# Four graph layers on one core: the first layer splits the raw adjacency in pairs of tiles, with the scale on the features

**Profile.** How to read it: one execution, slowest core, us unless ns; L and a number is a source line. 1 busy time by engine, 2 the same in 40 slices (tenths; PEclk the granted TensorE clock), 3 DMA queues, 4 the chain that set the end, 5 groups by cost and what they waited for, 6 DMA issues and landing times.

```text
span 724.6 us, 10577 instructions
## 1 busy us (share of the span) xinstructions
PE 663.5 (92%) x3952; PEld 584.0 (81%) x3952; DVE 604.1 (83%) x1072; ACT 373.4 (52%) x603; POOL 194.2 (27%) x176
## 2 busy tenths in 40 slices
PE   5589899999799999999886979999999999799994
PEld 4479899999799999999864758887887878588883
DVE  3788867989778989999979969899799798876673
ACT  2234334534535656656687589658668425234320
POOL 3753681106003333434285000000000024400000
PEclk9699999999899999999998999999999999899998
DMA  8992004000113131232222222212212163355501
GB/s 296 381 337 81 1 1 161 1 1 1 59 59 117 59 118 66 110 117 102 73 96 88 98 77 87 88 59 89 85 59 88 59 195 117 117 174 175 175 25 34
DMA packets 36482, 74.74 MB, mean 103 GB/s; under 512 B 3024, under 2 KB 9808, under 8 KB 34384
## 3 DMA queue, kind: packets, MB, share of 16 engines
q1 hardware_dynamic: 36432, 74.07, 29.5%
HBM read 71.96 MB, written 2.10 MB: 102 GB/s over the span
## 4 chain that ended last, share of the span: by engine, by line
PE 46%; DVE 26%; issue 5%; ACT 2%; POOL 2%; POOLq 0%; DVEq 0%; ACTq 0%
PE PS L157 13%; PE PS L737 8%; PE PS L1441 8%; PE PS L171 6%; PE PS L708 5%; PE PS L725 3%; DVE EL L1491 2%; DVE EM L1483 2%; DVE Zacc L1555 2%; DVE ring L901 2%; DVE ring L921 2%; PE PS L425 2%; DVE WL L912 2%; DVE stats L185 1%; DVE X L204 1%
## 5 line engine op out<-in xcount | busy, mean ns | idle before, releaser
L198 POOL TENSOR_TENSOR rstd<-rstd,mhalf 128x4 f32<-128x4 f32 x12 | 15.4, 1280 | 335.1 <-DVE rstd L193 335.1
L425 PE MATMUL PS<-UH,MH 128*128 128x256 f32 x256 | 76.1, 297 | 6.0 <-DVE ML L482 6.0
L1152 DVE TENSOR_TENSOR ML<-ring,MH 128x1024 fp32r<-128x1024 f32 x54 | 65.8, 1221 | 18.1 <-ACT MH L1236 17.5
L737 PE MATMUL PS<-UH,WH 128*128 128x256 f32 x256 | 76.2, 298 | 0.8 <-DVE WL L912 0.8
L803 ACT ACTIVATE WH<-PS 128x512 fp32r<-128x512 f32 x64 | 37.8, 593 | 74.9 <-PE PS L725 74.9
L425 PE MATMUL PS<-UH,ML 128*128 128x256 f32 x256 | 74.7, 292 | 0.0
L425 PE MATMUL PS<-UL,MH 128*128 128x256 f32 x256 | 74.6, 292 | 0.0
L737 PE MATMUL PS<-UH,WL 128*128 128x256 f32 x256 | 73.2, 286 | 0.0
L737 PE MATMUL PS<-UL,WH 128*128 128x256 f32 x256 | 73.2, 286 | 0.0
L869 POOL TENSOR_TENSOR row_dots<-X,GW 128x256 f32<-128x256 f32 x64 | 50.6, 821 | 47.5 <-DVE X L946 45.3
L1236 ACT ACTIVATE MH<-ring 128x1024 fp32r<-128x1024 f32 x32 | 33.9, 1060 | 54.5 <-PE PS L1441 45.3
(11 more groups left out here) (190 smaller groups left out, 2016.9 us busy)
## 6 DMA issues: line engine op xcount, KB each, us to landing
ring<-adjT SPq DMA_DIRECT2D x20, 1024.0 KB, 5.1
ring<-adj SPq DMA_DIRECT2D x16, 1024.0 KB, 4.7
ring<-adjT SPq DMA_DIRECT2D x32, 512.0 KB, 3.6
A<-adjT SPq DMA_DIRECT2D x12, 1024.0 KB, 14.3
X<-x SPq DMA_DIRECT2D x4, 512.0 KB, 11.6
out<-X SPq DMA_DIRECT2D x4, 512.0 KB, 5.4
bias<-b SPq DMA_DIRECT2D x3, 128.0 KB, 4.8
A<-W_saT SPq DMA_DIRECT2D x1, 256.0 KB, 3.3
```

Source lines behind the costliest of these rows:

```text
L425: last = pe.matmul(PS[:, 2 * c + i // 2, (i % 2) * D:(i % 2) * D + D], m[:, n % SLOTS0, cols], u[:, t, :], start=False, stop=(t == NT - 1 ...
L737: last = pe.matmul(PS[:, 6 + t % 2, 0:D], w[:, jt, :], u[:, jt, :], start=(jt == 0 and n == 0), stop=(jt == NT - 1 and n == 2))
L1152: eng.tensor_tensor(ML2[:, h % HS, :, :], raw, MH2[:, h % HS, :, :].bitcast(F32), ALU.subtract).then_inc(half_low, 1)
```

**Starting point.**

| | us |
|---|---|
| median of 3 runs | 725.1 (722.75 to 726.36) |
| the profiled execution's own time | 726.43 |
| its span in the trace | 724.6 |
| TensorE matmuls busy | 663.5 (92%) |
| VectorE busy | 604.1 (83%) |
| ScalarE busy | 373.4 (52%) |
| GpSimd busy | 194.2 (27%) |
| mean granted TensorE clock, share of full | 0.961 |

**Reference program.**

```python
def _L0_gnn_ref(x, adj, W, b):
    deg = adj.sum(axis=1)
    dis = (deg + EPS) ** (-0.5)
    a_norm = dis[:, None] * adj * dis[None, :]
    h = a_norm @ x
    return h @ W.T + b

x = _layernorm(x + _L0_gnn_ref(x, adj, L0_gnn_W, L0_gnn_b), axis=-1)
x = _layernorm(x + _L1_gnn_ref(x, adj, ...), axis=-1)
x = _layernorm(x + _L2_gnn_ref(x, adj, adj, ...), axis=-1)
x = _layernorm(x + _L3_gnn_ref(x, adj, ...), axis=-1)
```

**Patch.**

- The adjacency is split unscaled, two tiles of 128 x 512 in one instruction. The high part goes to four slots of pairs, the low part is written over the adjacency itself (`AL` has the addresses of `A`, `AL0` those of `ring`).
- The features are scaled by `dis` instead: the raw `x @ W.T` goes to `XW` (which has the addresses of `UL`), ScalarE writes the high part with the scale, VectorE the low part. All four transforms come ahead of the first product.
- The degrees of chunks 0 and 1 are column sums on VectorE, two tiles in one instruction. Those of chunks 2 and 3 come from the rows of `adj` itself: eight tiles of 128 x 2048 are loaded into two slots, and ScalarE sums each row with a copy and an accumulator. GpSimd keeps the inverse roots and the bias.
- The loads are put in another order, the attention vectors of the third layer come after the first degrees, and the transposes for the second layer come after pairs 28, 30 and 31 of 32, with all their splits behind the last pair's.

```diff
-SLOTS0 = 4
+PAIRS0 = 4
...
+        with ExitStack() as lay:
+            XW = sb(lay, "XW", [P, NT, D])
+            AL0 = sb(lay, "AL0", [P, NT, CW], F32R)
...
+            AL = [AL0] + [sb(lay, f"AL{c}", [P, NT, CW], F32R) for c in range(1, NC)]
...
-            MH = sb(lay, "MH0", [P, SLOTS0, CW], F32R)
-            ML = sb(lay, "ML0", [P, SLOTS0, CW], F32R)
+            MH = sb(lay, "MH0", [P, PAIRS0, 2, CW], F32R)
...
+        pairs0 = [(UJ * q + 2 * i, c) for q, c in order for i in range(UJ // 2)]
+        last_pair = {c: max(n for n, p in enumerate(pairs0) if p[1] == c) for c in range(NC)}
+        first_use = {c: min(n for n, p in enumerate(pairs0) if p[0] >= c * TC) for c in range(NC)}
+
+        turned_after = (28, 30, 31)
+        rows_summed_after = {4: 8, 6: 9, 7: 10, 8: 11, 14: 12, 15: 13, 16: 14, 17: 15}
...
+        def natural_slot(t):
+
+            return A[NC - 1][:, NT - UJ:NT, :] if t % 2 == 0 else ring[:, 0:UJ, :]
+
+        def raw_features(t):
+            return XW[:, t, :]
...
+            def load_natural(t):
+
+                if t % 2:
+                    sp.wait_ge(done0, 2)
+                else:
+                    sp.wait_ge(xw_out, 2 * NC)
+                    sp.wait_ge(wlr_out, 1)
+                if t >= 10:
+                    sp.wait_ge(nat_summed, t - 9)
+                sp.dma_start(natural_slot(t).rearrange("p r n -> p (r n)"), adj_rows[t, :, :])\
+                    .then_inc(nat_loaded[t % 2], 16)
...
+            load_x(0)
+            sp.dma_start(W0T[:, :, :], weight("W0T")).then_inc(w0_loaded, 16)
+            load_unit(0, 0)
+            load_x(1)
+            load_unit(0, 1)
+            load_x(2)
+            load_unit(0, 2)
+            load_unit(0, 3)
+            load_x(3)
...
             for q in range(NU):
                 load_unit(1, q)
-            load_x(2)
-            load_x(3)
-            for q in range(NU):
-                load_unit(2, q)
-            for q in range(NU - 1):
-                load_unit(3, q)
-            sp.wait_ge(wlr_out, 1)
-            sp.wait_ge(xw_out, 2 * NC)
-            load_unit(3, NU - 1)
+            load_natural(8)
             load_all(sp, [(bias0[:, :], T["b0"].partition_broadcast(P)),
                           (GW[:, 2, :], T["Wa"][0, D:2 * D].partition_broadcast(P)),
                           (GW[:, 3, :], T["Wb"][0, D:2 * D].partition_broadcast(P))], w0_loaded)
+            load_unit(2, 0)
+            load_natural(9)
+            load_unit(2, 1)
+            load_natural(10)
+            load_natural(11)
+            load_unit(2, 2)
+            load_unit(2, 3)
+            load_unit(3, 0)
+            load_unit(3, 1)
+            load_unit(3, 2)
+            for t in range(12, NT):
+                load_natural(t)
+            sp.wait_ge(nat_summed, 7)
+            load_unit(3, NU - 1)
...
-            for c in range(NC):
-                for q in range(NU):
-                    add_degrees(pool, c, q, 1, deg_odd)
+            pool.wait_ge(made, 4)
+
+            def inverse_degrees(c):
                 t = slice(TC * c, TC * c + TC)
-                pool.wait_ge(made, 4)
-                pool.wait_ge(deg_read, 2 * c + 2)
+                pool.wait_ge(deg_read, c + 1)
                 pool.tensor_tensor(dis[:, t], dis[:, t], mhalf[:, :], ALU.pow).then_inc(dis_ready, 1)
...
+            inverse_degrees(0)
+            inverse_degrees(1)
+            add_bias(0)
+            inverse_degrees(2)
+            add_bias(1)
+            inverse_degrees(3)
+            add_bias(2)
+            add_bias(3)
...
-                    act.activation(UH[:, t:t + 2, :].rearrange("p t d -> p (t d)"), PS[:, xw_bank(c, p), :],
-                                   ACT.Copy).then_inc(xw_high, 1)
+                    act.activation(XW[:, t:t + 2, :].rearrange("p t d -> p (t d)"),
+                                   PS[:, xw_bank(2 * c + p), :], ACT.Copy).then_inc(xw_copied, 1)
 
             def high(n):
-                t, c = products0[n]
+                t, c = pairs0[n]
                 act.wait_ge(a_loaded[c][t // UJ], 16)
-                act.wait_ge(dis_ready, t // UJ + 1)
-                if n >= SLOTS0:
-                    act.wait_ge(done0, n - SLOTS0 + 1)
...
-                act.activation(MH[:, n % SLOTS0, :], A[c][:, t, :], ACT.Copy,
-                               scale=dis[:, t:t + 1]).then_inc(high0, 1)
+                if n >= PAIRS0:
+                    act.wait_ge(done0, n - PAIRS0 + 1)
+                act.activation(MH[:, n % PAIRS0, :, :], A[c][:, t:t + 2, :], ACT.Copy).then_inc(high0, 1)
+
+            def scale_features(c):
+
+                act.wait_ge(dis_ready, c + 1)
+                act.wait_ge(xw_copied, 2 * c + 2)
+                for t in chunk_tiles(c):
+                    act.activation(UH[:, t, :], raw_features(t), ACT.Copy,
+                                   scale=dis[:, t:t + 1]).then_inc(scaled_high, 1)
+
+            def sum_natural(t):
+
+                act.wait_ge(nat_loaded[t % 2], 16 * ((t - 8) // 2 + 1))
+                row = natural_slot(t).rearrange("p r n -> p (r n)")
+                act.activation(row, row, ACT.Copy, accum_out=deg[:, t:t + 1]).then_inc(nat_summed, 1)
 
             transform(0)
             transform(1)
-            for n in range(len(products0)):
-                for c in (2, 3):
-                    if n == transformed_after[c] + AHEAD:
-                        transform(c)
-                if n - 4 in turned_after[:2]:
-                    for i in range(DK):
-                        job_high(act, DK * turned_after.index(n - 4) + i)
+            transform(2)
+            high(0)
+            high(1)
+            transform(3)
+            scale_features(0)
+            high(2)
+            high(3)
+            for n in range(PAIRS0, len(pairs0)):
                 high(n)
-            for i in range(DK):
-                job_high(act, 2 * DK + i)
+                if n in rows_summed_after:
+                    sum_natural(rows_summed_after[n])
+                for c in range(1, NC):
+                    if n == first_use[c] + 1:
+                        scale_features(c)
+            for n in range(DK * (NC - 1)):
+                job_high(act, n)
 
         @parts.tensor
         def _(pe):
...
             def degrees(c):
 
                 pe.wait_ge(deg_summed, c + 1)
                 if c:
-                    pe.wait_ge(deg_read, 2 * c)
-                else:
                     pe.wait_ge(gw_made, 1)
                 for j in range(TC):
...
-                t, c = products0[n]
-                pe.wait_ge(features0, 4 if n == 0 else t // 2 + 1)
+                t, c = pairs0[n]
                 pe.wait_ge(low0, n + 1)
...
+                for r in range(2):
+                    pe.wait_ge(features0, t + r + 1)
+                    for i in range(TC):
+                        cols = slice(i * P, i * P + P)
+                        mh = MH[:, n % PAIRS0, r, cols]
+                        ml = AL[c][:, t + r, cols]
+                        for k, (m, u) in enumerate(((mh, UH), (mh, UL), (ml, UH))):
+                            last = pe.matmul(PS[:, 2 * c + i // 2, (i % 2) * D:(i % 2) * D + D],
+                                             m, u[:, t + r, :], start=False,
+                                             stop=(t + r == NT - 1 and k == 2 and i % 2 == 1))
                 last.then_inc(done0, 1)
 
+            pe.wait_ge(made, 4)
             pe.wait_ge(w0_loaded, 16)
+            turn_x(0)
             transform(0)
+            turn_x(1)
             transform(1)
+            turn_x(2)
+            transform(2)
+            turn_x(3)
             degrees(0)
+            transform(3)
+            attention_vectors()
             pe.wait_ge(zeros_made, 1)
-            for n in range(len(products0)):
+            pe.wait_ge(features0, 2)
+            for n in range(len(pairs0)):
                 product(n)
+                if n == 2:
+                    degrees(1)
                 if n in turned_after:
                     for i in range(DK):
                         prepare_job(pe, DK * turned_after.index(n) + i)
-                for c in (2, 3):
-                    if n == transformed_after[c]:
-                        transform(c)
-                for c in range(1, NC):
-                    if n == degrees_after[c]:
-                        degrees(c)
 
...
+            def add_degrees(c, q):
+
+                a, t = A[c], UJ * q
+                v.wait_ge(a_loaded[c][q], 16)
+                if q == 0:
+                    if c:
+                        v.wait_ge(deg_out, c)
+                    steps(v.tensor_tensor(TT[:, :, :], a[:, t:t + 2, :], a[:, t + 2:t + 4, :], ALU.add))
+                else:
+                    for i in range(2):
+                        steps.wait()
+                        steps(v.tensor_tensor(TT[:, :, :], TT[:, :, :], a[:, t + 2 * i:t + 2 * i + 2, :], ALU.add))
...
             def degree_columns(c):
+
```

(233 more changed lines are left out.)

16 lines of the change are left out of this document (6 added, 10 removed).

**After the run.** Faster: a run takes 1.1% less time than it did.

The kernel after takes 716.5 us (median of 5 runs, 714.98 to 718.62) where the one before takes 725.1: a ratio of 0.9893, 95% interval 0.9864 to 0.9922. It is faster by 8.6 us, not by 23; 716.5 lies above the range. The profiled execution took 714.98 us, its span is 713.0 us.

The account below looks back on a forecast made before the run. The first layer's 768 product matmuls took 114 us where 87 us would do, held up by waits, transforms and transposes. Terms: 11 + 6 + 9 - 3 = 23 us saved, giving 702 us, range 693 to 713.

Parts of the forecast that it names:

- 8 to 10 us of waits: First layer's products: one subtraction per pair and no degree sums of two chunks on VectorE and GpSimd save 8 to 10 us.
- the start: Ahead of the first layer's products: first split waits only for features, first product at 30 us, 11 us earlier.
- 6 us forecast: First layer's product phase: the transforms of two chunks leave it, saving about 6 us.
- the start's 10 us: Behind the load of columns 0 (some 20 us): summing, inverse root, third transform and scaling take about 10 us more.
- The phase: First layer's products, about 41 to 155 us, 114 us: transforms leaving and fewer waits counted as 6 + 9 us.
- the 8 product matmuls from 50 to 56 us: First layer of the kernel before: only 8 matmuls in that stretch, read as waits for the low part.
- The end: End of the first layer: third chunk's transposes and splits behind the last product hold up the last rows by about 2.5 us.
- the later layers keep their times: Behind the first layer: no change in time forecast, so the whole gain lies in the first layer.

**Why the prediction had the direction right and the size wrong.**

**The main cause of what was gained.** The kernel got faster because GpSimd's degree adds no longer run beside VectorE. While they ran, a VectorE instruction on 512 columns took 1.7 us instead of 0.7 us, VectorE was full, and TensorE did 29 product matmuls in 6 us instead of 52. The kernel before without GpSimd's adds for the last two chunks, and with nothing else changed but the wait for them, took 715.8 us instead of 724.7 us; the kernel after with the column sums of those chunks put back on both engines took 729.9 us instead of 716.5 us, and beside GpSimd's adds the subtraction for a pair of tiles took 2.31 us instead of 1.22 us. So the degrees from whole rows, summed by ScalarE at 1.91 us a tile, carry the gain: without them the rest of the change was 5 us slower than the kernel before. What one instruction for two tiles is worth by itself no run shows. The prediction had the pairs and the sums together as "8 to 10 us of waits", from the counts of instructions that go; 8.9 us fits it, but its mechanism, the two engines slowing each other, was not named, so the fit of the size is luck in part.

The Trainium skill, page "SBUF — State Buffer", section "Who interferes with whom", says that a VectorE instruction with two inputs in SBUF contends with a GpSimd instruction that reads SBUF. By that rule the traces agree: 3.46 us for two adds beside GpSimd's, 1.41 us for the same two without.

**Where the forecast failed: the start.** Of the 23 us forecast, 11 us were to come from the start: the prediction put the first product at 41 us before and at 30 us after. It was at 31.7 us before and at 41.1 us after, a loss of 9.4 us. Two errors made this term:

- The start before was read from a stretch that began at 38 us and held 25 product matmuls, as if nothing stood ahead of it. The stretch ahead of it held 36. What looked like the start was the end of a pause of 2.6 us. Read at 31.7 us, a start at 30 us would have gained 1.7 us, not 11.
- The start after was summed as one chain (degree steps, third transform, scaling), about 10 us behind the last load. But each engine works in the order of its queue. On VectorE the first two low parts stood ahead of the last degree sums and waited for ScalarE, which stood behind the third transform on TensorE: the degree matmuls came at 31.6 us. With those two low parts moved behind the sums they came at 25.3 us, the products started 6.7 us sooner (34.4 us), and the kernel took 709.7 us.

**A shift booked as a gain.** The transforms of two chunks were taken out of the product phase (6 us forecast; in the kernel before each took 1.0 us of transposes, a wait of 0.7 us and 3.7 us of products, 11 us for both). Only the third transform was named in the start's 10 us and the fourth was not, though all four then stood in TensorE's queue ahead of the first product. With these two put back between the products the start came 7.8 us sooner, the phase was 12.6 us longer, and the kernel took 718.75 us against 716.5 us, at ratios to the kernel before whose intervals overlap: nearly a shift.

**The phase.** Forecast to shrink by 15 us (from 114 us, as its start was read too late), it shrank by 19.8 us, from 123.6 us to 103.8 us. By an estimate from the traces 11 us of that are the transforms and 7 us GpSimd's adds, without which the kernel before had its last rows at 148.4 us instead of 155.3 us. One reading behind the forecast was wrong: the 8 product matmuls from 50 to 56 us, taken for waits on the low part, stood beside a transform that kept TensorE busy; all waits of the products for low parts made 6.0 us. The phase would have shrunk further: TensorE stood still for 3.1 us at 50 us, as the second degree matmuls waited for VectorE's seven adds of chunk 1, and did only 37 matmuls in the 6 us from 56 us, at a granted clock of 0.65. With three of these adds put into an earlier idle gap of VectorE the hole was gone, and the kernel took 713.05 us.

**The end.** The last transposes and splits ahead of the last rows cost 2.3 us where 2.5 us were forecast. That the later layers keep their times holds roughly: the first layer ended 8.1 us sooner and the medians lie 8.6 us apart, but the two profiled executions differ by another 3.5 us behind the first layer, within the spread of single executions (722.75 to 726.36 us before).

With both changes of order on VectorE, the first two low parts behind the first sums and three adds of chunk 1 earlier, the kernel took 704.7 us: 11.8 us lay in two places where a sum of degrees stood behind other work in VectorE's queue. That this is close to the 702 us forecast is luck in part: its first product came at 35.8 us, still 4 us later than in the kernel before and not 11 us sooner, and a phase shorter by 22.7 us than before, where 15 us were forecast, made up for it.

**What to carry to other kernels.**

Work moved ahead of a phase goes onto the start's bill: write the queue of each engine from time zero, and look for an instruction whose input comes from an engine further behind. A starting point is read as the first instruction of its group in the timeline, not from a stretch that happens to begin near it. Before splitting elementwise work on SBUF between VectorE and GpSimd, compare the time of one VectorE instruction with and without GpSimd beside it; a third engine with idle time, here ScalarE, can be the better place even with 8 MB more to load.

**What the runs showed of the hardware.**

VectorE and GpSimd together were no faster than VectorE alone would be, by an estimate: while GpSimd did 6 adds in 10.0 us, VectorE did 6 instructions of 1.7 us, and by itself it does each in 0.7 to 0.8 us, so that all 12 would take it about 9 us (12 times these). No run gave VectorE all 12.

After some pauses TensorE is granted a lower clock for a while. Behind the wait of 6.27 us the degree matmuls took 1.87 us instead of 0.95 us and 16 transform matmuls 5.15 us instead of 3.72 us; a pause of 3.1 us left the next 6 us at 0.65 of the full clock (its levels are 1.2 and 2.4 GHz, so 0.65 is a mean of the two). These two waits cost about as much again: 0.92 and 1.43 us behind 6.27 us, and behind 3.1 us 15 matmuls fewer at about 0.115 us each, 1.7 us by this estimate, and 0.8 us for the degree matmuls (1.87 us against 1.05 us without the pause).

The length of the pause alone did not decide it. In the kernel before a pause of 2.6 us at 38 us was followed by the full clock (1.00 from 38 to 44 us). Behind the same wait of 1.89 us the 16 transform matmuls took 3.72 us in the run with the low parts moved (1.00 from 28 to 32 us) and 5.41 us in the run with both changes of order (0.74 and 0.50).
